# Nine unread products ahead, one behind each pair of transposes of xn, and new orders on all engines

**Trace summary.** One profiled execution on the slowest core, in us unless ns is written; L12 is line 12 of the kernel. 1 busy time (PEld: TensorE's weight loads), 2 busy tenths in 40 slices (PEclk: granted clock), 3 DMA queues, 4 the chain that ended last, 5 costly groups with the idle time before them and its releaser, 6 DMA issues.

```text
span 39.0 us, 827 instructions; the slowest of 8 cores (37.1 to 39.0 us)
## 1 busy us (share of the span) xinstructions
PE 32.9 (84%) x235; PEld 25.8 (66%) x235; DVE 25.5 (65%) x85; ACT 26.4 (68%) x79; POOL 18.4 (47%) x47
## 2 busy tenths in 40 slices
PE   1999963999999989979991849999999999999600
PEld 1334443988898889479971649565664989899400
DVE  0600697500599998999999787769999958191000
ACT  0770295361999999998899995763279996852500
POOL 3786068000070729999728079800889993000000
PEclk9999999999999999999999999999999999999999
DMA  0069727999830000000000000000000000002231
GB/s 0 0 145 290 153 44 200 269 318 303 326 122 0 0 0 0 0 0 0 8 0 17 8 0 0 0 0 0 0 0 0 0 0 0 17 0 67 67 101 33
DMA packets 2548, 2.43 MB, mean 62 GB/s; under 512 B 240, under 2 KB 2416, under 8 KB 2544
## 3 DMA queue, kind: packets, MB, share of 16 engines
q1 hardware_dynamic: 2400, 2.25, 21.0%
q10 hardware_dynamic: 144, 0.13, 1.0%
HBM read 2.11 MB, written 0.26 MB: 61 GB/s over the span
## 4 chain that ended last, share of the span: by engine, by line
PE 50%; ACT 22%; DMA 9%; DVE 7%; POOL 3%; issue 2%
DMA x_in<-in_x 9%; PE bank L1110 7%; PE bank L1072 6%; PE bank L1028 6%; PE bank L1082 5%; PE bank L938 5%; PE bank L1019 4%; PE bank L1022 4%; PE bank L1020 4%; ACT L817 3%; ACT w_wide L736 3%; PE bank L930 3%; ACT x_less L769 3%; PE bank L1013 3%; ACT q_t L728 2%
## 5 line engine op out<-in xcount | busy, mean ns | idle before, releaser
L915 PE MATMUL bank<-const-bfloat16-1.0 128*128 128x512 bf16 x10 | 4.4, 629 | 0.8 <-PEq L1237 0.8
L628 POOL TENSOR_TENSOR k_turned<-k_rope 128x256 f32<-128x256 f32 x2 | 1.5, 726 | 5.4 <-DVE k_rope L367 5.4
L801 ACT ACTIVATE silu<-bank,x_rstd 128x352 f32<-128x352 f32 x4 | 2.2, 553 | 2.1 <-PE bank L1072 2.0
L915 PEld LDWEIGHTS bank<-const-bfloat16-1.0 128*128 128x128 bf16 x10 | 1.3, 141 | 3.0 <-issue 3.0
L367 DVE SCALAR_TENSOR_TENSOR k_rope<-k,rope 128x256 f32<-128x256 f32 x4 | 1.5, 420 | 2.8 <-ACT k L719 2.8
L1013 PE MATMUL bank<-floor_row,const-bfloat16-1.0 128*128 128x384 bf16 (+1 forms) x9 | 2.7, 315 | 0.7 <-DVE w_t L448 0.7
L1072 PE MATMUL bank<-w_t,xq_t 128*128 128x352 f32 x8 | 3.2, 476 | 0.0
L1110 PE MATMUL bank<-w_t,hq_t 128*128 128x128 f32 x24 | 3.1, 279 | 0.0
L504 DVE SCALAR_TENSOR_TENSOR hq_t<-bank,h_scale_t 128x384 f32<-128x384 f32 x4 | 2.2, 553 | 1.5 <-PE bank L1022 0.9
L1082 PE MATMUL bank<-w_t,xq_t 128*128 128x352 f32 x8 | 3.1, 466 | 0.0
L938 PE MATMUL bank<-w_kv,xn_t 128*128 128x256 f32 x8 | 2.9, 523 | 0.0
(11 more groups left out here) (136 smaller groups left out, 109.3 us busy)
## 6 DMA issues: line engine op xcount, KB each, us to landing
w_ffn<-in_w_ffn SPq DMA_DIRECT2D x3, 192.0 KB, 5.6
q_tables<-in_q_tables SPq DMA_DIRECT2D x1, 512.0 KB, 6.8
rope<-in_rope SPq DMA_DIRECT2D x1, 256.0 KB, 5.8
out<-y SPq DMA_DIRECT2D x4, 64.0 KB, 1.6
x_in<-in_x ACTq DMA_DIRECT2D x1, 128.0 KB, 3.6
x_in<-in_x SPq DMA_DIRECT2D x1, 128.0 KB, 3.4
bias_rows<-in_bias_rows SPq DMA_DIRECT2D x1, 128.0 KB, 3.3
w_kv<-in_w_kv SPq DMA_DIRECT2D x1, 128.0 KB, 4.2
```

The costliest lines, as they stand in the source:

```text
L915: return nc.tensor.matmul(to[:, :], nc.const_aps.tensor(1.0, [P, P], BF16), nc.const_aps.tensor(1.0, [P, 512], BF16), start=True, stop=True)
```

**Starting point.**

| what | value |
|---|---|
| time of three runs | 40.89 us median, 40.77 to 42.97 us |
| the profiled execution | time 40.88 us, span of its slowest core (core 2) 39.0 us |
| spans of cores 0 to 7 | 37.7, 37.7, 39.0, 37.3, 37.3, 37.1, 37.6, 37.2 us |
| granted TensorE clock | 1.0 on every core |
| busy shares, core 2 | TensorE 84%, ScalarE 68%, VectorE 65%, GpSimd 47% |

**Task.**

```python
def layer(x):                              # 8 x 512 x 128
    x = x + attention(layernorm(x))
    return x + ffn(layernorm(x))

def attention(x):                          # 16 heads of 8 channels
    q = gelu(x @ Wq.T + bq) + 0.21
    k = gelu(x @ Wk.T + bk) + 0.21
    v = x @ Wv.T + bv
    q_r, k_r = rope(q), rope(k)
    z = 1 / (einsum('bhnd,bhd->bhn', q, k.mean(tokens)) + 1e-6)
    kv = einsum('bhnd,bhne->bhde', k_r * n**-0.5, v * n**-0.5)
    res = einsum('bhnd,bhde->bhne', q_r, kv) * z + x
    return (res - mean(res)) / sqrt(var(res) + 1e-12) * gamma + beta

def ffn(x):                                # 128 -> 352 -> 128
    h = silu(fp4(x) @ fp4(w_gate).T) * (fp4(x) @ fp4(w_up).T)
    return fp4(h) @ fp4(w_down).T

def fp4(x):                                # blocks of 16 of the last dimension
    scale = max(max|x| / 6, 1e-12)
    return nearest of 0, .5, 1, 1.5, 2, 3, 4, 6 to |x| / scale, times sign and scale
```

**Modification.** One more unread product of 512 columns goes ahead of everything else (nine behind the two that mark the key and value banks), and one follows each of the two pairs of transposes of xn. The two products that open the denominators' banks trade places, and the second of them goes behind the key sum. The rest moves whole steps within the lists of the four engines; no step is added there or taken out.

```diff
--- before.py
+++ after.py
@@ -60,7 +60,7 @@
 WEIGHTS = ("gate", "up", "down")
 GATE, UP, DOWN = range(3)
 PACK_COLUMNS = P + 2 * HEADS + 1
-WARM_UP = 8
+WARM_UP = 9
 
 
 def build(nc, x, w_kv_in, pack_in, bias_rows_in, w_ffn_in, rope_in, q_tables_in, rows_in, out):
@@ -518,24 +518,24 @@
             rope_keys(0)
             weight_amax(GATE)
             weight_amax(UP)
-            place_eps(0)
             key_heads()
             rope_keys(1)
             weight_amax(DOWN)
             invert_denominators(0)
             weight_scales()
+            mask_heads()
             widen_z(0)
-            mask_heads()
             invert_denominators(1)
+            place_eps(0)
             place_eps(1)
             place_eps(2)
             widen_z(1)
             queries_over_den(0)
             even_queries(0)
             odd_queries(0)
-            place_eps(3)
             queries_over_den(1)
             even_queries(1)
+            place_eps(3)
             odd_queries(1)
             times_gamma(0)
             times_gamma(1)
@@ -546,13 +546,13 @@
             x1_amax(0)
             times_gamma(3)
             x1_ratio(0)
+            weight_values(UP)
             add_attention(2)
             add_attention(3)
-            weight_values(UP)
+            x1_values(0)
             x1_amax(1)
-            x1_values(0)
+            weight_values(DOWN)
             x1_ratio(1)
-            weight_values(DOWN)
             hidden(0)
             hidden_amax(0)
             x1_values(1)
@@ -564,11 +564,11 @@
             hidden_amax(2)
             hidden(3)
             hidden_inverse(2)
+            hidden_values(0)
             hidden_amax(3)
-            hidden_values(0)
             hidden_inverse(3)
+            hidden_ratio(3)
             hidden_values(1)
-            hidden_ratio(3)
             hidden_values(2)
             hidden_values(3)
 
@@ -673,9 +673,9 @@
                 nc.gpsimd.memset(h_ratio[:, :, HIDDEN:], 0.0)
                 nc.gpsimd.memset(h_square[:, :, HIDDEN:], 0.0).then_inc(pads_set, 1)
 
-            make_identity()
             set_pads()
             set_power()
+            make_identity()
             make_head_mask()
             make_centring()
             in_rstds(0)
@@ -685,25 +685,25 @@
             weight_below()
             weight_ratio(GATE)
             weight_ratio(UP)
+            weight_ratio(DOWN)
             add_beta()
-            weight_ratio(DOWN)
             res_rstds(0)
             res_rstds(1)
             widen_x1(0)
+            x1_means()
             x1_rstds(0)
             widen_x1(1)
-            x1_means()
             x1_rstds(1)
+            widen_hidden(0)
             hidden_below(0)
-            widen_hidden(0)
             pool_hidden_ratio(0, 1)
+            widen_hidden(1)
             hidden_below(1)
-            widen_hidden(1)
             pool_hidden_ratio(1, 2)
             widen_hidden(2)
             hidden_below(2)
+            pool_hidden_ratio(2, 3)
             widen_hidden(3)
-            pool_hidden_ratio(2, 3)
 
         @block.scalar
         def _(act):
@@ -843,30 +843,30 @@
 
             start_loads()
             load_gelu()
+            lifts()
             place_biases(0)
+            centre_input(0)
+            centre_input(1)
+            centre_input(2)
             place_biases(1)
-            lifts()
             keep_xn(0)
             keep_xn(1)
             negative_sines()
+            centre_input(3)
             keys(0)
-            centre_input(0)
-            centre_input(1)
             keys(1)
+            queries(0)
             values(0)
-            queries(0)
             values(1)
-            centre_input(2)
-            centre_input(3)
+            mean_of_beta()
             queries(1)
+            centre_beta()
             load_silu()
-            mean_of_beta()
-            centre_beta()
             widen_weight(GATE)
             widen_weight(UP)
-            widen_weight(DOWN)
             keep_kv()
             weight_square(GATE)
+            widen_weight(DOWN)
             weight_square(UP)
             weight_scale_t(GATE)
             res_variance(0)
@@ -875,36 +875,36 @@
             centre_gamma(1)
             res_variance(2)
             res_variance(3)
+            weight_square(DOWN)
+            centre_gamma(2)
+            x1_variance(0)
             weight_scale_t(UP)
+            centre_gamma(3)
+            x1_square(0)
+            x1_scale_t(0)
             weight_scale_t(DOWN)
-            centre_gamma(2)
-            centre_gamma(3)
-            x1_variance(0)
             x1_variance(1)
-            x1_square(0)
-            weight_square(DOWN)
-            x1_scale_t(0)
             x1_variance(2)
             x1_variance(3)
-            x1_scale_t(1)
             silu_of(0)
             x1_square(1)
+            x1_scale_t(1)
             silu_of(1)
             silu_of(2)
             place_x1(0)
+            hidden_square(0)
             silu_of(3)
-            hidden_square(0)
-            place_x1(1)
             hidden_scale_t(0)
-            place_x1(2)
             hidden_square(1)
             hidden_scale_t(1)
+            place_x1(1)
+            place_x1(2)
+            place_x1(3)
+            hidden_square(2)
+            outputs(0)
+            hidden_square(3)
             hidden_scale_t(2)
-            hidden_square(2)
-            hidden_square(3)
             hidden_scale_t(3)
-            place_x1(3)
-            outputs(0)
             outputs(1)
             outputs(2)
             outputs(3)
@@ -929,6 +929,7 @@
                     pe.wait_ge(xn_done, t + 1)
                     last = nc.tensor.transpose(xn_bank[j][:, s * P:(s + 1) * P], xn[:, t, :], identity[:, :])
                 last.then_inc(xn_turned, 1)
+                keep_warm(1)
 
             def project_keys_values(j):
                 pe.wait_ge(w_kv_loaded, 16)
@@ -1113,45 +1114,45 @@
 
             mark_key_value_banks()
             keep_warm(WARM_UP)
-            open_denominators(1)
+            open_denominators(0)
             turn_xn(0)
-            open_denominators(0)
             turn_xn(1)
             project_keys_values(0)
             project_keys_values(1)
             project_queries(0)
             sum_keys()
+            open_denominators(1)
             project_queries(1)
-            open_residual(0)
             denominators(0)
-            weight_floor(GATE)
             keys_times_values(0)
+            weight_floor(UP)
             keys_times_values(1)
             denominators(1)
+            weight_floor(GATE)
+            centre_kv()
             turn_z(0)
-            centre_kv()
             open_residual(1)
-            open_residual(2)
-            weight_floor(UP)
             turn_z(1)
             weight_scale_turn(GATE)
+            open_residual(2)
+            open_residual(0)
             attend(0)
             weight_grid(GATE)
             open_residual(3)
             attend(1)
+            weight_grid(UP)
             weight_scale_turn(UP)
-            weight_floor(DOWN)
+            x1_scale_turn(0)
             weight_scale_turn(DOWN)
-            x1_scale_turn(0)
-            weight_grid(UP)
             x1_floor(0)
             x1_grid(0)
+            weight_floor(DOWN)
             weight_grid(DOWN)
-            x1_scale_turn(1)
             gate(0)
             up(0)
+            x1_floor(1)
+            x1_scale_turn(1)
             gate(1)
-            x1_floor(1)
             x1_grid(1)
             up(1)
             hidden_floor(0)
@@ -1162,14 +1163,14 @@
             hidden_scale_turn(0)
             hidden_grid(0)
             hidden_scale_turn(1)
+            hidden_scale_turn(2)
             hidden_floor(1)
-            hidden_scale_turn(2)
             hidden_grid(1)
             down(0)
+            hidden_floor(2)
+            hidden_grid(2)
             hidden_scale_turn(3)
             hidden_floor(3)
-            hidden_floor(2)
-            hidden_grid(2)
             hidden_grid(3)
             down(1)
             down(2)
```

**Outcome.** Run time went down by 4.5%.

The changed kernel takes 39.14 us (median of four runs, 38.93 to 39.36 us) against 40.95 us (40.77 to 42.97 us) for the kernel before beside it. Executions over 1.5% above the fastest of their kernel count as slow, as the one of 42.97 us does, and the fast ones alone give a ratio of 0.955, 95% interval 0.951 to 0.959. In the profiled execution (39.21 us) the cores' spans are 36.9, 36.7, 37.4, 36.8, 36.9, 37.0, 36.9 and 37.1 us. The core at 39.0 us is gone, and the others are shorter as well.

A forecast was written before the change was run, and what follows sets the result against it. The prediction took one late core, with projections partly at 1.2 GHz, to bound the kernel at its start. Its sum was 40.9 - 1.1 + 0.2 - 0.6 - 0.1 = 39.3 us, range 38.6 to 40.5 us.

The forecast's parts named there:

- clock term: Start of the kernel: with the added products every core reaches 2.4 GHz by the first projection, minus 1.1 us.
- the product ahead of the projections: Start: the unread product behind the second pair of transposes of xn delays the projections, plus 0.2 us.
- The middle: TensorE's waits for x_wide and w_t before opening the x1 bank: earlier up-weight rounding and w_t start xq_t 0.6 us sooner.
- The early orders: Between the keys: ScalarE's input centring leaves the gap, but nearly full VectorE gains little, 0.1 us.
- The hidden stage: Hidden stage of the kernel: bound by TensorE, which keeps its work, so no gain.

**Why the prediction was right, and which steps of it were not.**

**The time and its main cause: right.** 39.3 us was forecast and 39.14 us measured, a gain of 1.8 us. The main cause is the one named: in most executions of the kernel before, TensorE's clock is low in the projections of some core, the slowest core is the time, and the added products end that. The three unread products added to the old kernel alone took it from 41.09 to 40.04 us, 1.05 us of the gain. All new orders without the products left it at 40.61 us: one to four cores had a granted clock of 0.955 or 0.956 in each of four executions, and in the profiled one two cores had projections of 3.3 and 3.4 us instead of 1.9 us. What the products change is how often a core is late. In 18 of the 21 executions of the kernel before that were timed beside the experiments some core has a span of 38.8 us or more; the other three have no span above 38.2 us, and with 39.45 to 40.09 us they are about as quick as the kernel with the products.

In the five profiled executions with a product behind each pair of transposes none of 40 cores had projections over 1.90 us; in the four without, 4 of 32 took 2.86 to 3.59 us, one each in two of them and two in one. One kernel limits this: with the products and a part of the middle orders, three of four executions still had one to three cores at 0.957. They have no trace, so whether the clock fell in the projections or later, where that kernel has a new stall of 1.08 us, isn't known.

The Trainium skill, "TensorE: Matmul & The Clock Gate", section "What's actually happening", says that the low level is TensorE's default and that activity lifts it; the traces agree, as the first unread products run 0.43 us apart and later ones of the same 512 columns 0.22 us.

**Which product does it, and what it prevents: incomplete.** The prediction named all three together, the ninth because it fills 0.43 us of the 0.95 us of idle time, and the two behind the transposes, of which one costs 0.2 us. The ninth alone gave 39.87 to 42.50 us, with a granted clock of 0.916 in one or two cores of the two executions above 42 us. The two behind the transposes alone gave 39.60 to 40.02 us, a gain of 1.14 us, which the ninth doesn't add to. The prediction looked at one profiled core, which reached 2.4 GHz only within its projections. In the traces of the two kernels with new orders or two moves and no added product, three cores had reached it before, idled 1.25 to 1.72 us and fell back about as the projections began. The prediction has no such fall, and in the 21 executions of before it is no rare one: 23 of the 41 cores with a span of 38.8 us or more have a mean clock of 0.915 to 0.957, the others one of 1.0. With products among the transposes, cores that idled 1.32, 1.37 and 1.51 us did not fall.

**The size of the clock term: 1.1 us forecast, 1.05 us by the products alone.** That already holds their own cost. The 0.2 us forecast for the product ahead of the projections is right too: first transpose to x_ratio is 13.54 us in the quickest cores of before and 13.73 to 13.75 us with the products. So by estimate (1.05 and 0.2 us) the clock itself gives back some 1.25 us at the median, a little more than the 1.1 us read from one core; one that falls pays up to 1.7 us (15.22 against 13.53 us). The core compared in the two profiled executions would have misled: between its traces only 0.47 us of the gain lies there, and in the trace after ScalarE waits 0.69 us for the rotary table's DMA there, which it doesn't before.

**The middle, 0.6 us forecast: the size right (0.67 us), the mechanism incomplete.** Rounding the up weight sooner and writing its w_t ahead of two attention sums was to bring it. These two moves alone made the stretch from x_ratio to xq_t longer, 2.75 us against 2.47 us, since VectorE then waited 0.84 us for x_scale_t. With ScalarE's square and scale copy of x1 put ahead of the second variance it fell to 2.00 us, but TensorE then stood 1.08 us at the second pair's scales ahead of the gate product, and the kernel took 40.90 us with every core at full clock and 41.67 us at the median. Only with those moved behind the first gate and up products, and xq_t ahead of the second amax, did it come to 1.80 us and the kernel to 39.45 us. The step that failed is the reading that the wait for w_t, which the trace names ahead of the floor, is the only limit: once w_t came early, the scale copy on ScalarE came last, and behind it the order of TensorE's own list. That the 0.6 us forecast from the two moves came out is in part luck: by themselves they cost 0.28 us in this stretch, and the rest of the set, which the prediction didn't price, brought the gain.

**The early orders, 0.1 us forecast for taking ScalarE's input centring out from between the keys: nothing.** Five cores of the changed kernel need 13.73 to 13.77 us from first transpose to x_ratio; with the products and the old orders five need 13.74 or 13.75 us.

**The hidden stage, nothing forecast: right for the stretch as a whole.** xq_t to the last output copy is 13.16 us before and 13.14 us after. With the products and the middle orders alone it takes 13.30 us, so the remaining orders, those of the hidden stage among them, give back some 0.16 us there.

**The sum.** 1.05 us for the products and 0.69 us for the two later stretches give 1.74 us of the 1.81 us measured. The shares come from different chips and executions, so the last tenth isn't resolved.

**What to carry to other kernels.**

On eight cores read the start of every core, not only of the slowest: one core of eight at the low TensorE clock sets the time, and one may rise late where another falls back. Here the unread products helped among the small steps just behind an idle stretch (39.78 us against 40.92 us), and one more ahead of it alone did not (41.25 against 41.09 us). Compare many executions, and not one profile each: the best ones of before were as fast as those with the products. When a step is moved ahead on one engine, follow each input of its reader: a single move can lengthen the stretch, as here by 0.28 us, and pay only as one of a set.

**What the runs showed of the hardware that was not expected.**

TensorE's clock fell to its low level behind an idle stretch of 1.25 to 1.72 us when only two pairs of transposes and one or no small product followed, and stayed up behind idle stretches of 1.32 to 1.51 us when a 512-column product followed each pair. Without such products the cores that kept the clock had idled less, 1.21 us at most, so it is the cores with the products that show that idle time alone doesn't decide. What does decide was not measured.

The page shows that fall (a granted clock of 0.5 in the slices that lie within the projections), but not the low level at the start: the late core of the kernel before has a granted clock of 1.0 throughout, and its unread products are 0.43 us apart all the same. The trace's clock records themselves explain it. In that core the first record, of full clock, starts at 9.64 us, and the page counts all time ahead of it as 1.0; the projections are 0.43 us apart up to there and 0.22 us behind it. In core 4 the first record starts at 3.76 us, where the spacing of the unread products falls from 0.43 to 0.22 us. The Trainium skill, "TensorE: Matmul & The Clock Gate", section "Seeing it yourself", calls the trace's clock events on trn2 unreliable; those of these cores fit the spacings, at the rise as at the falls.

The arrival of x differs by up to 1.1 us between the cores of one execution, with the same program on each: in the profiled kernel before VectorE starts on x at 3.17 to 4.25 us, and the first transposes follow at 5.40 to 6.48 us. How long TensorE idles ahead of them depends on this and on its clock, as the ten unread products take 3.69 us where the clock rises early and 4.43 us where it rises late.
